# Moving the first weight's low half, batch 1's statistics and its powers in the opening of a Macaron block on one core

## The chip, the cores and the metric

The kernel runs on one core of a Trainium2 chip. The metric is the device time of one execution in microseconds. Each time given is the median of the runs shown, and one further execution was profiled. Engine names: PE is TensorE (its weight loads are PEld), DVE is VectorE, ACT is ScalarE, POOL is GpSimd, SP is SyncE, which here only issues DMAs.

## What is computed

Eight batch elements of 256 rows by 256 columns in fp32 pass a block of three parts. `_layernorm` has no gain and no bias.

```python
x = x + 0.5 * _L0_ffn_ref(_layernorm(x), w_gate, w_up, w_down)   # silu(x Wg) * (x Wu), then Wd; hidden 1024
x = x + _L0_attn_ref(_layernorm(x), gamma, w_qkv, w_out)         # unit-norm rows * gamma, 16 heads, 4 kv heads, rope, causal
x = x + 0.5 * _L0_ffn_ref(_layernorm(x), w_gate, w_up, w_down)
```

## The kernel before

Every fp32 matmul operand is kept as two tensors, a high half (rounded to fp32r, named `..._hi`) and a low half (the difference to it, `..._lo`); a product is three matmuls: high by high, high by low, low by high. The weights come in 12 pieces of 384 or 512 KB into four staging slots in the tensor `probs`. Piece 0 is the first half of the gate weight, 1 the first half of the up weight, 2 and 3 the second halves, 4 and 5 the down weight, 6 to 9 the qkv weight, 10 and 11 the output weight. ACT writes a piece's high half (`split_hi`, L498); DVE (`split_lo`, L672, or L674 for qkv) or, for pieces 4, 5, 10 and 11, POOL (`split_lo`, L341) writes its low half.

All engines run lists of calls written out by hand, one for the opening (batch 0's first feed-forward part and attention, with batch 1's first feed-forward part woven in), one for a loop of six turns, one for the ending. An engine takes its list strictly in order, and semaphores hold it. What matters in the opening:

- SP loads piece i only when the low half of piece i-4 is written (`sp.wait_ge(*lo_done(i - 4))`), in order. Behind piece 9 come two rope tables, the mask, and then piece 10.
- Layer norm: DVE takes `statistics` (L686, L694) and raises `ln_var`; POOL's `powers` (L358, L360, L361, L351) makes the reciprocal root and the shift; ACT's `normal_rows` (L505) writes the normalised rows `xn`; PE transposes them (`x_transposes`, L987); ACT writes the high half (`x_hi`, L512) and DVE the low half (`x_lo`, L727) of the transposed rows `xf_t`.
- Feed-forward runs in pairs of 128-column blocks, four pairs F0 to F3 for each batch. For a pair PE runs `gate` and then `up` (12 matmuls of 256 columns each), ACT `tanh` (L601), DVE `gate_product` (L859) and `up_product` (L867), ACT `hidden_hi` (L609), POOL `hidden_lo` (L435), PE `down`. A `gate` waits for the `gate_product` of the pair before it (one PSUM bank for all gates). Counts in brackets, as `hidden_lo(3)`, are from 0.
- The first `gate` waits for `x_lo` and for the low half of piece 0:

```python
pe.wait_ge(t_lo, turn.at(t_lo, c["ff"]))
if c["F"] < PAIRS and c["F"] % 2 == 0:
    weight(c["F"])
```

- `hidden_hi(n)` waits for `up_product(n)` and for `down(n-2)`. The third `hidden_hi` stands ahead of batch 1's `normal_rows` in ACT's list, the fourth behind it.
- PE opens with `keep_warm` (L973), matmuls on zeros whose result is not used, while the first loads arrive.

Of the kernel before, what the change touches and what calls it, by code (L numbers as in the profile page):

```python
# [85 lines left out]
def build(nc, x, w_gate, w_up, w_down, w_qkv, w_out, gamma, rope, mask, eye, out):  # L86
    ctx = ExitStack()
    with ctx:
        def sb(name, shape, dt=F32, align=32):
            return ctx.enter_context(nc.sbuf_tensor(name, shape, dt, align_bytes=align))  # L90
# [34 lines left out]
        xf_t = [sb(f"xf_t_{s}", [P, KC, SEQ], F32R) for s in ("hi", "lo")]  # L125
# [9 lines left out]
        x2 = sb("x2", [P, NT, DIM])  # L135
# [112 lines left out]
        def stage(i):  # L248
            _, a, n = pieces[i][0].shape
            return probs[:, i % 4].rearrange("p g k -> p (g k)")[:, 0:a * n].rearrange("p (a n) -> p a n", a=a)  # L250
# [77 lines left out]
        def _(pool):  # L328
# [9 lines left out]
            def split_lo(i):  # L338
                pool.wait_ge(w_hi, turn.at(w_hi, i + 1))
                _, dst, _ = pieces[i]  # L340
                nc.gpsimd.tensor_tensor(dst[1], stage(i), dst[0].bitcast(F32), ALU.subtract).then_inc(w_lo_pool, 1)  # L341

            def settle(instruction):

                instruction.then_inc(pool_own, 1)
                c["own"] += 1
                pool.wait_ge(pool_own, turn.at(pool_own, c["own"]))

            def shift_rows():

                nc.gpsimd.tensor_tensor(shift[:], less_mean[:], power_out[:, 0], ALU.mult).then_inc(shift_set, 1)  # L351

            def powers(unit=False):

                pool.wait_ge(ln_var, turn.at(ln_var, c["LN"] + 1))
                if c["LN"]:
                    pool.wait_ge(xn_ready, turn.at(xn_ready, c["LN"]))
                nc.gpsimd.tensor_tensor(power_in[:], mean_var[:, :, 1].unsqueeze(1).broadcast_to([P, 2, NT]), eps_row[:],  # L358
                                        ALU.add)
                settle(nc.gpsimd.tensor_scalar(less_mean[:], mean_var[:, :, 0], -1.0, None, ALU.mult))  # L360
                power = nc.gpsimd.tensor_tensor(power_out[:], power_in[:], exponent[:], ALU.pow)  # L361
                if unit:
                    power.then_inc(ln_pow, 1)
                else:
                    settle(power)
                    shift_rows()
                c["LN"] += 1
# [13 lines left out]
            def row_add(part, t, i):  # L381

                slot = c["Q"] % 2
                pool.wait_ge(rope_mul, turn.at(rope_mul, c["Q"] + 1))
                if part == "ending" and t == 0 and i == 0:
                    pool.wait_ge(x_sent, turn.at(x_sent, 16 + 16 * (BATCH - 2)))

                pool.wait_ge(t_ready, turn.at(t_ready, c["T0"] + (TILE0_DONE[part][i] if t else 0)))
                c_part, s_part = (x[:, slot].rearrange("p h n -> p (h n)") for x in (rope_c, rope_s))
                if i < 2:  # L390
                    c_part, s_part = (x.rearrange("p (j h g f) -> p j h g f", j=2, h=2, g=GROUP) for x in (c_part, s_part))
                    for h, op in enumerate((ALU.subtract, ALU.add)):
                        to = q_rot[:, i, :, :, DH // 2 * h:DH // 2 * h + DH // 2].rearrange("p g j f -> p j g f")
                        last = nc.gpsimd.tensor_tensor(to, c_part[:, :, h], s_part[:, :, 1 - h], op)
                else:
                    c_part, s_part = (x[:, 0:KV_HEADS * DH].rearrange("p (h j f) -> p h j f", h=2, j=KV_HEADS)
                                      for x in (c_part, s_part))
                    for h, op in enumerate((ALU.subtract, ALU.add)):
                        for copy in range(2):
                            last = nc.gpsimd.tensor_tensor(k_rot[:, :, copy, DH // 2 * h:DH // 2 * h + DH // 2],  # L400
                                                           c_part[:, h], s_part[:, 1 - h], op)
                last.then_inc(rope_sum, 1)
                c["Q"] += 1
# [27 lines left out]
            def hidden_lo():  # L431
                slot = c["F"] % 2
                pool.wait_ge(h_hi, turn.at(h_hi, c["F"] + 1))
                pool.wait_ge(dn_done, turn.at(dn_done, c["F"] - 1))
                nc.gpsimd.tensor_tensor(  # L435
                    hid_lo[:, slot].rearrange("p c n -> p (c n)"), hid[:, slot],
                    hid_hi[:, slot].rearrange("p c n -> p (c n)").bitcast(F32),
                    ALU.subtract).then_inc(h_lo, 1)
                c["F"] += 1
# [10 lines left out]

            c["T0"] = -1

            powers(), hidden_lo(), split_lo(4), hidden_lo(), split_lo(5), powers(), hidden_lo(), hidden_lo()
            powers(True), hidden_lo(), split_lo(10), row_add("opening", 0, 0), row_add("opening", 0, 1)
            row_add("opening", 0, 2), row_add("opening", 1, 0), row_add("opening", 1, 1), split_lo(11), hidden_lo()
            pool.wait_ge(x_sent, turn.at(x_sent, 16))
# [199 lines left out]
        def _(dve):  # L656
# [11 lines left out]
            def split_lo(i):  # L668
                dve.wait_ge(w_hi, turn.at(w_hi, i + 1))
                _, dst, k = pieces[i]  # L670
                if k is None:
                    nc.vector.tensor_tensor(dst[1], stage(i), dst[0].bitcast(F32), ALU.subtract).then_inc(w_lo, 1)  # L672
                else:
                    nc.vector.scalar_tensor_tensor(out=dst[1], in0=stage(i), scalar=gamma_sb[:, k:k + 1],  # L674
                                                   in1=dst[0].bitcast(F32), op0=ALU.mult, op1=ALU.subtract
                                                   ).then_inc(w_lo, 1)

            def statistics(src):

                if c["LN"]:  # L680
                    before = turn.apart(dve, shift_set, c["LN"])
                    if turn.now is not None:
                        dve.wait_ge(eye_in, 16)
                    dve.wait_ge(shift_set, before)
                for t in range(NT):
                    last = nc.vector.bn_stats(stats[:, t], src[:, t])  # L686
                last.then_inc(dve_own, 1)
                c["own"] += 1
                value = turn.apart(dve, dve_own, c["own"])
                if turn.now is not None:  # L690
                    dve.wait_ge(eye_in, 16)
                dve.wait_ge(dve_own, value)
                for t in range(NT):
                    last = nc.vector.bn_aggr(mean_var[:, t], stats[:, t])  # L694
                last.then_inc(ln_var, 1)
                c["LN"] += 1

            def first_statistics():
                dve.wait_ge(x_loaded, turn.at(x_loaded, 16 * (c["X"] + 1)))
                statistics(x_in)  # L700
                c["X"] += 1
# [22 lines left out]
            def lo(dst, src, hi):  # L724

                dve.wait_ge(t_hi, turn.at(t_hi, c["T"] + 1))
                nc.vector.tensor_tensor(dst, src, hi.bitcast(F32), ALU.subtract).then_inc(t_lo, 1)  # L727
                c["T"] += 1

            def x_lo(dst):  # L730
                lo(dst[1][:].rearrange("p k s -> p (k s)"), t_bank(c)[:], dst[0][:].rearrange("p k s -> p (k s)"))
# [123 lines left out]
            def gate_product():  # L855

                slot = c["F"] % 2
                dve.wait_ge(th_done, turn.at(th_done, c["F"] + 1))
                nc.vector.scalar_tensor_tensor(out=hid[:, slot], in0=hid[:, slot], scalar=1.0, in1=bank[G_BANK][:],  # L859
                                               op0=ALU.add, op1=ALU.mult).then_inc(gate_used, 1)  # L860

            def up_product():

                slot = c["F"] % 2
                dve.wait_ge(u_ready, turn.at(u_ready, c["F"] + 1))
                dve.wait_ge(gate_used, turn.at(gate_used, c["F"] + 1))
                nc.vector.tensor_tensor(hid[:, slot], hid[:, slot], bank[U_BANK][:], ALU.mult  # L867
                                        ).then_inc(mul_done, 1)
                c["F"] += 1
# [31 lines left out]
            c["T0"] = -1  # L901

            dve.wait_ge(x0_loaded, turn.at(x0_loaded, 16))
            statistics(x2), x_lo(xf_t), split_lo(0), split_lo(1), split_lo(2), split_lo(3), gate_product()
            up_product(), gate_product(), up_product(), gate_product(), up_product(), first_statistics()
            gate_product(), split_lo(6), up_product(), x_lo(xf_t), split_lo(7), ffn_residual(x1_next, x2)
            attention_statistics(), gate_product(), up_product(), unit_shift(), split_lo(8), split_lo(9), x_lo(xa_t)
            gate_product(), up_product()
# [378 lines left out]
```

## Time and profile before

| what | value |
|---|---|
| median of 3 runs | 572.73 us (571.22 to 573.49) |
| the profiled execution, its own time | 571.38 us |
| its span, first to last instruction | 569.6 us |
| busy: PE, PEld, DVE, ACT, POOL | 97%, 92%, 73%, 67%, 66% |
| mean granted TensorE clock | 0.997 of full speed |

The span is 1.8 us shorter than the execution's own time. PE is the busiest engine over the whole span, so a stretch in which PE stands or runs slowly is what can be won or lost.

### The profile page before, as it was taken

The numbers are of one execution on the slowest core, as the hardware profiler recorded it, in microseconds if no ns is written. First come the engines' busy times: TensorE is split into PE (matmuls) and PEld (weight loads), VectorE is DVE, ScalarE is ACT, GpSimd is POOL, SyncE is SP. The second block draws the span as 40 slices with busy tenths as digits, with TensorE's granted clock in tenths as the row PEclk, the third lists the DMA queues.
The fourth block names the chain that finished last, engine by engine and source line by source line (L and its number), as shares of the span: only waits on it lengthen the run. The fifth ranks groups of instructions, "written<-read, shape, count | busy, mean of one in ns | idle before, by whom it ended". The sixth has DMA issues, their size and how long they took to land.

```text
span 569.6 us, 13671 instructions
## 1 busy us (share of the span) xinstructions
PE 552.9 (97%) x4364; PEld 525.7 (92%) x4364; DVE 414.3 (73%) x1207; ACT 379.6 (67%) x1013; POOL 373.1 (66%) x410
## 2 busy tenths in 40 slices
PE   7989999999999999999999999999999999899997
PEld 4978989999999999999999999999999999789997
DVE  4569985769586786769867795868867697698432
ACT  4565973689637993589746896379935897479322
POOL 1748553977569683987759775795839876545422
PEclk9999999999999999999999999999999999999999
DMA  6530000620017000340006200260004400000001
GB/s 201 177 103 2 1 20 1 160 65 20 1 47 192 0 18 18 98 123 0 18 18 167 54 18 0 58 182 0 18 18 112 109 0 0 20 1 2 1 1 38
DMA packets 28090, 29.70 MB, mean 52 GB/s; under 512 B 2976, under 2 KB 25888, under 8 KB 28064
## 3 DMA queue, kind: packets, MB, share of 16 engines
q1 hardware_dynamic: 28064, 29.37, 18.5%
q8 instruction: 14, 0.23, 0.2%
q14 instruction: 12, 0.10, 0.1%
HBM read 8.39 MB, written 2.10 MB: 18 GB/s over the span
## 4 chain that ended last, share of the span: by engine, by line
PE 78%; DVE 7%; POOL 5%; issue 4%; SPq 2%; ACT 2%; DMA 0%; POOLq 0%; ACTq 0%; DVEq 0%
PE bank L978 51%; PE bank L987 9%; PE bank L1116 6%; PE bank L1086 5%; PE bank L1111 3%; PE bank L1082 2%; DVE q_t L753 2%; SPq L295 2%; DVE hid L859 1%; PE bank L973 1%; ACT hid L601 1%; POOL power_out L361 1%; SPq L284 1%; DVE probs L817 1%; DVE rope_s L772 1%
## 5 line engine op out<-in xcount | busy, mean ns | idle before, releaser
L426 POOL TENSOR_TENSOR probs<-probs,inv_sum 128x512 f32<-128x512 f32 (+1 forms) x64 | 94.0, 1470 | 50.9 <-DVE inv_sum L827 50.9
L569 ACT ACTIVATE probs<-probs,neg_max 128x128 f32<-128x128 f32 (+1 forms) x256 | 113.2, 450 | 3.7 <-DVE neg_max L817 3.5
L435 POOL TENSOR_TENSOR hid_lo<-hid,hid_hi 128x512 fp32r<-128x512 f32 x64 | 82.7, 1295 | 37.9 <-ACT hid_hi L609 37.3
L978 PE MATMUL bank<-xf_t_hi,gate_hi 128*128 128x256 f32 x256 | 75.3, 294 | 4.5 <-issue 2.6
L978 PE MATMUL bank<-down_hi,hid_hi 128*128 128x256 f32 x256 | 72.5, 283 | 0.6 <-POOL hid_lo L435 0.6
L978 PE MATMUL bank<-xf_t_hi,up_hi 128*128 128x256 f32 x256 | 72.2, 282 | 0.0
L978 PE MATMUL bank<-xf_t_lo,gate_hi 128*128 128x256 f32 x256 | 72.0, 281 | 0.0
L978 PE MATMUL bank<-xf_t_hi,gate_lo 128*128 128x256 f32 x256 | 71.8, 281 | 0.0
L978 PE MATMUL bank<-xf_t_hi,up_lo 128*128 128x256 f32 x256 | 71.3, 278 | 0.0
L978 PE MATMUL bank<-xf_t_lo,up_hi 128*128 128x256 f32 x256 | 71.3, 278 | 0.0
L978 PE MATMUL bank<-down_hi,hid_lo 128*128 128x256 f32 x256 | 71.2, 278 | 0.0
L978 PE MATMUL bank<-down_lo,hid_hi 128*128 128x256 f32 x256 | 71.2, 278 | 0.0
L601 ACT ACTIVATE hid<-bank 128x512 f32<-128x512 f32 x64 | 38.2, 597 | 46.6 <-PE bank L978 37.3
L859 DVE SCALAR_TENSOR_TENSOR hid<-hid,bank 128x512 f32<-128x512 f32 x64 | 43.7, 682 | 27.8 <-ACT hid L601 27.5
L978 PEld LDWEIGHTS bank<-xf_t_hi,gate_hi 128*128 128x128 f32 x256 | 48.6, 190 | 8.4 <-issue 4.3
L817 DVE CUSTOM_DVE_ANT_0 probs<-bank,mask_sb 128x256 f32<-128x256 f32 (+1 forms) x160 | 55.1, 390 | 1.7 <-PE bank L1086 1.4
L987 PE MATMUL bank<-eye_sb,probs 128*128 128x128 f32 x384 | 51.8, 273 | 0.1
L445 POOL TENSOR_TENSOR o_t_lo<-o_sums,o_t_hi 128x512 fp32r<-128x512 f32 x24 | 31.1, 1295 | 30.6 <-ACT o_t_hi L594 30.6
L569 ACT ACTIVATION_READ_ACCUMULATOR probs<-probs,neg_max 128x1 f32 x256 | 49.9, 195 | 0.0
L978 PEld LDWEIGHTS bank<-down_hi,hid_hi 128*128 128x128 f32 x256 | 48.2, 188 | 1.5 <-POOL hid_lo L435 0.8
L609 ACT ACTIVATE hid_hi<-hid 128x512 fp32r<-128x512 f32 x64 | 39.6, 628 | 14.8 <-PE bank L978 8.2
L978 PEld LDWEIGHTS bank<-xf_t_lo,gate_hi 128*128 128x128 f32 x256 | 48.9, 191 | 0.0
(142 smaller groups left out, 1803.8 us busy)
## 6 DMA issues: line engine op xcount, KB each, us to landing
q_t<-rotated SPq DMA_DIRECT2D x96, 128.0 KB, 2.6
k_t<-rotated_k SPq DMA_DIRECT2D x48, 128.0 KB, 2.6
x_in<-in_x SPq DMA_DIRECT2D x7, 256.0 KB, 2.7
out<-y_out SPq DMA_DIRECT2D x7, 256.0 KB, 2.1
probs<-in_w_qkv SPq DMA_DIRECT2D x4, 384.0 KB, 5.0
probs<-in_w_gate SPq DMA_DIRECT2D x2, 512.0 KB, 6.3
probs<-in_w_up SPq DMA_DIRECT2D x2, 512.0 KB, 6.9
probs<-in_w_down SPq DMA_DIRECT2D x2, 512.0 KB, 5.4
```

What stands on the lines that cost most here:

```text
L426: nc.gpsimd.tensor_tensor(part, part, inv_sum[:, slot].unsqueeze(2).broadcast_to([P, GROUP, keys]), ALU.mult).then_inc(p_done, 1)
L435: nc.gpsimd.tensor_tensor(hid_lo[:, slot].rearrange("p c n -> p (c n)"), hid[:, slot], hid_hi[:, slot].rearrange("p c n -> p (c n)").bitca ...
L445: nc.gpsimd.tensor_tensor(o_t[1][:, t, jp].rearrange("p g s -> p (g s)"), o_sums[:], o_t[0][:, t, jp].rearrange("p g s -> p (g s)").bitcas ...
L569: last = nc.scalar.activation(part, part, ACT.Exp, bias=neg_max[:, slot, g:g + 1], scale=-1.0, accum_out=row_sum[:, slot, g:g + 1])
L601: nc.scalar.activation(hid[:, slot], bank[G_BANK][:], ACT.Tanh, scale=0.5).then_inc(th_done, 1)
L609: nc.scalar.activation(hid_hi[:, slot].rearrange("p c n -> p (c n)"), hid[:, slot], ACT.Copy).then_inc(h_hi, 1)
L817: last = nc.vector.tensor_tensor_reduce(part, bank[S_BANKS[pair]][:, g % 2 * SEQ:g % 2 * SEQ + keys], mask_sb[:, SEQ - keys:SEQ] if masked ...
L859: nc.vector.scalar_tensor_tensor(out=hid[:, slot], in0=hid[:, slot], scalar=1.0, in1=bank[G_BANK][:], op0=ALU.add, op1=ALU.mult).then_inc( ...
L978: last = nc.tensor.matmul(dst, a[x], b[y], start=start and i == 0, stop=stop and i == 2, skip_group_check=shared)
L987: last = nc.tensor.transpose(t_bank(c)[:, i * P:i * P + P], block_in, eye_sb[:])
L1086: last = nc.tensor.matmul(dst, q_t[:, j, g, t * P:t * P + P], k_t[:, j, s, :], start=s == 0, stop=s == 1)
L1116: last = nc.tensor.matmul(bank[O_BANK][:], value_pair(kb, j), p_t[n % 2][s][:, kb], start=kb == 0 and s == 0, stop=kb == t and s == 1)
```

## The change

Three places in the opening's lists change; nothing is added or removed. DVE's list: `split_lo(0)`, the low half of the first gate piece, goes ahead of `x_lo`; `split_lo(3)`, that of the second up piece, goes from ahead of the first `gate_product` to behind the first `up_product`; `first_statistics`, batch 1's, goes ahead by one pair. POOL's list: batch 1's `powers` goes ahead of `split_lo(5)`.

```diff
-            powers(), hidden_lo(), split_lo(4), hidden_lo(), split_lo(5), powers(), hidden_lo(), hidden_lo()
+            powers(), hidden_lo(), split_lo(4), hidden_lo(), powers(), split_lo(5), hidden_lo(), hidden_lo()
...
-            statistics(x2), x_lo(xf_t), split_lo(0), split_lo(1), split_lo(2), split_lo(3), gate_product()
-            up_product(), gate_product(), up_product(), gate_product(), up_product(), first_statistics()
+            statistics(x2), split_lo(0), x_lo(xf_t), split_lo(1), split_lo(2), gate_product(), up_product()
+            split_lo(3), gate_product(), up_product(), first_statistics(), gate_product(), up_product()
```

On DVE, right behind batch 0's statistics (`x` is the loaded batch element, `bank` a PSUM bank, `probs` the staging slots), the difference of the change against before reads:

```order
 L686 BN_STATS stats<-x 128x6 x2
 L694 BN_AGGR mean_var<-stats 128x2 x2
-L727 TENSOR_TENSOR xf_t_lo<-bank,xf_t_hi 128x512
 L672 TENSOR_TENSOR gate_lo<-probs,gate_hi 128x2x512
+L727 TENSOR_TENSOR xf_t_lo<-bank,xf_t_hi 128x512
 L672 TENSOR_TENSOR up_lo<-probs,up_hi 128x2x512
 L672 TENSOR_TENSOR gate_lo<-probs,gate_hi 128x2x512
+L859 SCALAR_TENSOR_TENSOR hid<-hid,bank 128x512
+L867 TENSOR_TENSOR hid<-hid,bank 128x512
 L672 TENSOR_TENSOR up_lo<-probs,up_hi 128x2x512
 L859 SCALAR_TENSOR_TENSOR hid<-hid,bank 128x512
 L867 TENSOR_TENSOR hid<-hid,bank 128x512
```

The first low half now runs ahead of the rows' low part, and the first pair's two products run ahead of the fourth low half.

Further on in DVE's opening, around batch 1's statistics (`x_in` is batch 1's rows), it reads:

```order
-L859 SCALAR_TENSOR_TENSOR hid<-hid,bank 128x512
-L867 TENSOR_TENSOR hid<-hid,bank 128x512
-L859 SCALAR_TENSOR_TENSOR hid<-hid,bank 128x512
-L867 TENSOR_TENSOR hid<-hid,bank 128x512
 L686 BN_STATS stats<-x_in 128x6 x2
 L694 BN_AGGR mean_var<-stats 128x2 x2
+L859 SCALAR_TENSOR_TENSOR hid<-hid,bank 128x512
+L867 TENSOR_TENSOR hid<-hid,bank 128x512
 L859 SCALAR_TENSOR_TENSOR hid<-hid,bank 128x512
```

The statistics stand behind the second pair's products, ahead of the third's (of the four rows taken out, two are the first pair's, shown put in above).

On POOL, around the down weight's low halves (`down_lo`) and batch 1's powers (the four rows that end in `shift`), it reads:

```order
 L341 TENSOR_TENSOR down_lo<-probs,down_hi 128x1024
 L435 TENSOR_TENSOR hid_lo<-hid,hid_hi 128x512
-L341 TENSOR_TENSOR down_lo<-probs,down_hi 128x1024
 L358 TENSOR_TENSOR power_in<-mean_var,eps_row 128x4
 L360 TENSOR_SCALAR less_mean<-mean_var 128x2
 L361 TENSOR_TENSOR power_out<-power_in,exponent 128x4
 L351 TENSOR_TENSOR shift<-less_mean,power_out 128x2
+L341 TENSOR_TENSOR down_lo<-probs,down_hi 128x1024
 L435 TENSOR_TENSOR hid_lo<-hid,hid_hi 128x512 x2
```

The second down piece's low half now stands behind the powers. The lists of PE, ACT and SP are the same.

## Rows read from the trace of the kernel before

**Rows 1.** Timeline, all engines, 7.5 to 12 us: start, duration, engine, line, operation, [idle before].
```profile
7.58 1.04 ACT L498 ACTIVATE gate_hi<-probs 128x1024 fp32r<-128x1024 f32 x1
8.34 0.60 PE L987 MATMUL bank<-eye_sb,xn 128*128 128x128 f32 x4
...
9.61 0.69 DVE L727 TENSOR_TENSOR xf_t_lo<-bank,xf_t_hi 128x512 fp32r<-128x512 f32 x1 [4.98 <-ACT xf_t_hi L512]
10.22 1.21 DVE L672 TENSOR_TENSOR gate_lo<-probs,gate_hi 128x1024 fp32r<-128x1024 f32 x1
11.35 1.22 DVE L672 TENSOR_TENSOR up_lo<-probs,up_hi 128x1024 fp32r<-128x1024 f32 x1
11.37 1.05 ACT L498 ACTIVATE up_hi<-probs 128x1024 fp32r<-128x1024 f32 x1
11.53 0.46 PE L978 MATMUL bank<-xf_t_hi,gate_hi 128*128 128x256 f32 x1 [2.59 <-issue]
```

**Rows 2.** Stretches: busy us (and instructions) of PE, PEld, DVE, ACT, POOL; clock; DMA.
```profile
11.53:15.96 4.43, 4.43 (x25) 4.43 (x26) 4.00 (x4) 1.48 (x2) 0.00 (x0) 0.61 0.59 175
15.96:18.67 2.71, 2.71 (x26) 2.68 (x24) 1.21 (x2) 1.79 (x3) 1.08 (x1) 1.00 1.00 373
```

**Rows 3.** Timeline of POOL, 23 to 31 us.
```profile
23.08 2.40 POOL L341 TENSOR_TENSOR down_lo<-probs,down_hi 128x1024 fp32r<-128x1024 f32 x1
25.45 0.91 POOL L358 TENSOR_TENSOR power_in<-mean_var,eps_row 128x4 f32<-128x4 f32 x1
...
27.73 0.20 POOL L351 TENSOR_TENSOR shift<-less_mean,power_out 128x2 f32<-128x2 f32 x1
...
29.65 1.29 POOL L435 TENSOR_TENSOR hid_lo<-hid,hid_hi 128x512 fp32r<-128x512 f32 x1 [0.50 <-ACT hid_hi L609]
```

**Rows 4.** Timeline of PE, 18 to 32 us.
```profile
18.98 0.36 PE L978 MATMUL bank<-xf_t_hi,gate_hi 128*128 128x256 f32 x1
...
29.11 0.66 PE L987 MATMUL bank<-eye_sb,xn 128*128 128x128 f32 x4 [1.20 <-ACT xn L505]
...
31.02 0.36 PE L978 MATMUL bank<-down_hi,hid_hi 128*128 128x256 f32 x1
```

**Rows 5.** Timeline of ACT, 17 to 35 us.
```profile
17.51 0.60 ACT L601 ACTIVATE hid<-bank 128x512 f32<-128x512 f32 x1
...
26.60 0.63 ACT L609 ACTIVATE hid_hi<-hid 128x512 fp32r<-128x512 f32 x1 [0.59 <-PE bank L978]
27.97 1.09 ACT L505 ACTIVATE xn<-x_in,shift,power_out 128x256 f32<-128x256 f32 x2 [0.74 <-POOL shift L351]
28.96 0.61 ACT L609 ACTIVATE hid_hi<-hid 128x512 fp32r<-128x512 f32 x1
...
34.59 1.05 ACT L498 ACTIVATE out_hi<-probs 128x1024 fp32r<-128x1024 f32 x1
```

**Rows 6.** Timeline of DVE, 25 to 33 us.
```profile
25.22 1.08 DVE L674 SCALAR_TENSOR_TENSOR qkv_lo<-probs,gamma_sb,qkv_hi 128x768 fp32r<-128x768 f32 x1
26.22 0.67 DVE L867 TENSOR_TENSOR hid<-hid,bank 128x512 f32<-128x512 f32 x1
...
31.53 1.01 DVE L674 SCALAR_TENSOR_TENSOR qkv_lo<-probs,gamma_sb,qkv_hi 128x768 fp32r<-128x768 f32 x1
```

**Rows 7.** Timeline of DVE, then of POOL, end of the loop's first turn.
```profile
166.71 0.69 DVE L787 TENSOR_TENSOR rotated_k<-rotated_k 128x512 fp32r<-128x512 f32 x1 [0.87 <-ACT rotated_k L541]
...
160.73 0.22 POOL L360 TENSOR_SCALAR less_mean<-mean_var 128x2 f32<-128x2 f32 x1
...
166.79 0.69 POOL L360 TENSOR_SCALAR less_mean<-mean_var 128x2 f32<-128x2 f32 x1
```

**Rows 8.** Timeline of SP, and the DMA issues: count, KB each, median us to landing.
```profile
27.31 5.59 SPq L267 DMA_DIRECT2D probs<-in_w_out  x2
...
probs<-in_w_out SPq DMA_DIRECT2D x2, 512.0 KB, 4.4
```

**Rows 9.** PE's waits, whole span: us in total, times, longest us.
```profile
PE bank L987 <- ACT xn L505: 2.6, 3, 1.2
```

## The prediction, written before the result was known

> **What bounds the kernel now.** The table of the profile says that PE is busy nearly throughout, so I read PE's own waits first, then the timeline around each wait in the opening, engine by engine. The change touches only the opening, whose end is the start of the loop. Everything behind it runs by semaphores, not by a clock of its own, so a time won there is kept to the end unless a load or another engine takes it back.
>
> In the first 40 us PE stands or drags in three places that the change can reach.
>
> First, the first gate. PE's transposes end at 8.34 + 0.60 = 8.94, its next matmul starts at 11.53, 2.59 us later, with no releaser named [rows 1]. The code names two: `x_lo`, which ends at 9.61 + 0.69 = 10.30, and the low half of piece 0, which ends at 10.22 + 1.21 = 11.43, 0.10 before the matmul. The low half is last, though its high half is there at 7.58 + 1.04 = 8.62. DVE was simply not asked for it.
>
> Second, the clock. The next stretch has a granted clock of 0.61 and takes 4.43 us for the gate and up of pair F0; the same 24 matmuls of F1 take 2.71 us at 1.00 [rows 2]. PE runs at the lower level (1.2 GHz) for most of that stretch after standing for 2.59 us.
>
> Third, batch 1's normalised rows. PE waits 1.20 us for ACT's `xn` at 29.11 [rows 4]; that is the longest wait of its kind in the span [rows 9]. ACT had waited 0.74 us for POOL's shift before it could start [rows 5]. POOL ran `split_lo(5)` from 23.08 to 25.48 and the powers from 25.45 to 27.93 [rows 3].
>
> **The change, part by part.** *The first low half.* It may start when ACT's high half is there, at 8.62 + 0.03 = 8.65, and ends at 9.86. `x_lo` was ready at 9.61. Two low halves start 11.35 - 10.22 = 1.13 apart [rows 1], so `x_lo` starts at 8.65 + 1.13 = 9.78, 0.17 later than before, and ends at 10.47. With the same 0.10 the matmul starts at 10.57. Gain: 11.53 - 10.57 = **0.96 us**.
>
> *The second up piece.* A move of 1.2 us of DVE work behind two products. PE first needs it for the up of F2, which follows the gate that starts at 18.98 [rows 4]. It will be written some 2 us before that, so PE pays nothing; without that cover it would cost up to its 1.22 us. It also releases SP's load of piece 7, some 2 us later than before, whose high half ACT writes just ahead of the `hidden_hi` at 26.60 [rows 5]. I cost that at nothing too.
>
> *Statistics and powers.* In the frame of the old times (shifted as a whole by the first gain), POOL's powers now follow `hidden_lo(1)` at 23.08. Even with the old stretch of 27.93 - 25.45 = 2.48 us they end at 25.56, and ACT is not waiting for them any more: its list has `hidden_hi(2)` ahead, held by PE's first `down` until 26.60 and done at 27.23 [rows 5]. `normal_rows` follows without a gap, overlapping by 0.10 us as its next neighbour does (28.96 against 27.97 + 1.09), at 27.13 instead of 27.97. Gain: **0.84 us** of PE's 1.20 us; 0.36 of the wait is left, since `hidden_hi(2)` is next in line.
>
> *What the moved `split_lo(5)` meets.* It now runs after the powers. Their old 2.48 us hold a `power_in` of 0.91, against 0.20 for the equally small `shift` [rows 3]; without those 0.71 they take 1.77 and end at 24.85, and the split runs from there to 27.3 in the old frame. DVE's `split_lo(6)` is due at 25.22 and reads two SBUF operands, as POOL's split does. Rows show such a pair once the other way round: POOL's `less_mean`, 0.22 us by itself, took 0.69 when it started 0.08 after a DVE operation on two SBUF operands, and ended just behind it [rows 7]. In the powers of batch 1 the same is seen: `power_in` took 0.91 and ended at 26.36, DVE's split at 26.30 [rows 3, 6]. With POOL first the trace has one meeting: the split at 25.22 started 0.26 before POOL's old split ended and took 1.08 against 1.01 for its like at 31.53 [rows 6], 0.07 longer. Lower bound: it isn't held, cost 0. Upper bound: it is held until 0.19 before POOL's end (0.26 - 0.07), here 27.08, so for 1.86 us. I take the hold, since the two rows the other way round are nearest in kind. Behind the split on DVE stands `up_product(3)`: 26.22 becomes 28.08, its end 28.75. That feeds `hidden_hi(3)`, which stood behind `normal_rows` and would start at 28.96 - 0.84 = 28.12; now 28.78. Behind it come `hidden_lo(3)` (29.65 before) and the `down` that started at 31.02, 0.08 after `hidden_lo(3)` ended [rows 3, 4], so PE waits for it one for one. Loss: 28.78 - 28.12 = **0.66 us**.
>
> *The loads.* Piece 9 waits for `split_lo(5)`, now 27.3 instead of 25.48 in the old frame; the rope tables, the mask and piece 10 (27.31) are issued behind it on SP, 1.8 us later. Piece 10 would land at 27.31 + 1.8 + 4.4 = 33.5 [rows 8]. ACT's `split_hi` for it comes at 34.59 - 0.84 + 0.66 = 34.4 [rows 5]. Cost nothing, with 0.9 us of cover.
>
> *The clock.* PE's idle before the gate shrinks from 2.59 to 10.57 - 8.94 = 1.63 us. Lower bound of the gain: the clock falls as before, 0. Upper bound: it stays at 2.4 GHz. Then PE is faster by 4.43 - 2.71 = 1.72 us in that stretch, but ACT takes part of it back: `tanh` of F0 stands behind ACT's fourth high half, which ends at 11.37 + 1.05 = 12.42 [rows 1]. From a `tanh` to the next pair's gate it takes 18.98 - 17.51 = 1.47 us, from a gate to its `tanh` 17.51 - 15.96 = 1.55 us [rows 2, 4, 5]. So the gate of F2 starts at 12.42 + 1.47 + 1.55 + 1.47 = 16.91, against 18.98 - 0.96 = 18.02. Gain **1.11 us**. Rows decide between the two: a standing of 2.59 us had the low clock behind it, one of 1.20 us had not, and 1.63 is nearer to 1.20 [rows 1, 2, 4]. I take the kept clock, with moderate trust.
>
> Sum: 0.96 + 0.84 - 0.66 + 1.11 = 2.25 us. The profiled execution's own time is 571.38, so its counterpart is 569.1. The runs shown have a median 1.35 us higher, 572.73; I expect the same scatter after the change and give the time against the median: 572.73 - 2.25 = 570.5, 0.4% less. A measurement of this kernel can tell about 0.5%, 2.9 us, from no change; this sum is below it.
>
> **The rivals.**
> *The clock falls as before.* For: PE still stands for 1.63 us, and no row shows a standing between 1.20 and 2.59. Sum 1.14, time 571.6.
>
> *DVE is not held.* For: the one row with POOL first shows only 0.07 us. Then the 0.66 isn't lost: with the kept clock 2.91, time 569.8, at the edge of what can be told; with the fallen clock 1.80, time 570.9. The Trainium skill (SBUF — State Buffer, "Who interferes with whom") speaks against this one: a VectorE instruction with two SBUF inputs and a GpSimd instruction that reads SBUF exclude each other, and whichever comes first keeps the shared ports for the whole of its run. By that rule the sum keeps the loss. The rows with DVE first agree with it (0.69 for 0.22); the row with POOL first agrees only if the ports come free 0.19 us before POOL's recorded end.
>
> *Slower: DVE is passed over.* POOL's `hidden_lo(2)` follows `split_lo(5)` at once, for 1.29 us. If it gets the operands ahead of DVE's waiting split, the hold lasts until 27.3 + 1.3 - 0.2 = 28.4, 3.1 us in all, and the loss is 0.66 + 1.3 = 1.93. With the clock falling as it does in the profile of before, 0.96 + 0.84 - 1.93 = -0.13: the kernel is 0.1 us slower, 572.9. It decides from a hold of 3.0 us on (0.96 + 0.84 + 1.20 of slack behind the split). Against it: no row shows an operation passed over like this.
>
> *The start isn't won.* If PE waited for something else than the low half (the row names no releaser), 0.96 and the clock's 1.11 fall away; 0.84 - 0.66 leaves 0.2 us, time 572.5. Against it: the 0.10 between the end of the low half and the matmul.
>
> **How the numbers follow.** Clock kept and DVE held, my forecast: 0.38. Kept and not held: 0.19. Falls and held: 0.23. Falls and not held: 0.11. Passed over: 0.04. Start not won: 0.05. Against the profile's own time these reach from 568.5 to 571.5, against the median from 569.8 to 572.9. Which of the two bases the next runs have is not known, so the range takes 568.6 to 572.3; it leaves out part of the slow cases and the lowest end. Faster by over 0.5%: half of the kept-and-not-held case, which ends right at that bound, and a little of the forecast through the scatter, 0.15. Slower by over 0.5%: none of the cases by itself; 0.03 for something that I don't see. Within 0.5%: 0.82.
>
> **What would show it.** The first gate matmul at 10.6 us, right behind `x_lo`. The granted clock of the 2.7 us behind it: 1.00, or about half. Batch 1's transposes with a wait of 0.4 us or less, for `xn`, and `xn` right behind `hidden_hi`. `split_lo(6)` on DVE as one row of some 2.9 us that ends with POOL's second down split, and a wait of PE for `hidden_lo` ahead of the last `down` of batch 0; if the row takes 1.0 us the hold was wrong. The prediction is wrong if the gate of F2 starts later than 18.0, if PE waits longer than before at the third transposes (a late piece 10 on ACT would do that), or if the loop's first matmul doesn't come earlier by the sum.

## The result: 0.4% faster, with the two largest waits shortened

| what | before | changed kernel |
|---|---|---|
| median of 18 runs each | 572.72 us (571.22 to 573.62) | 570.37 us (569.01 to 571.83) |
| the profiled execution, its own time | 571.38 us | 569.74 us |
| its span | 569.6 us | 567.9 us |

The ratio is 0.9957 with a 95% interval of 0.995 to 0.9965: 2.35 us of the medians, against the 2.25 us of the sum. The two profiled executions differ by less, 1.64 us.

The timeline of all engines, 7.5 to 12 us, of the changed kernel answers to [rows 1]:

```profile
7.04 2.31 PE L973 MATMUL bank<-o_sums 128*128 128x512 f32 x5
...
8.55 1.23 DVE L672 TENSOR_TENSOR gate_lo<-probs,gate_hi 128x1024 fp32r<-128x1024 f32 x1 [4.03 <-ACT gate_hi L498]
...
9.19 0.60 PE L987 MATMUL bank<-eye_sb,xn 128*128 128x128 f32 x4
...
9.83 0.60 ACT L512 ACTIVATE xf_t_hi<-bank 128x512 fp32r<-128x512 f32 x1 [1.31 <-PE bank L987]
...
10.46 0.69 DVE L727 TENSOR_TENSOR xf_t_lo<-bank,xf_t_hi 128x512 fp32r<-128x512 f32 x1 [0.68 <-ACT xf_t_hi L512]
...
11.20 0.38 PE L978 MATMUL bank<-xf_t_hi,gate_hi 128*128 128x256 f32 x1 [1.41 <-DVE xf_t_lo L727]
```

The low half is taken as soon as ACT's high half is there, and the gate now starts behind `x_lo`, a releaser that the profile names. But the transposes start at 9.19 instead of 8.34, because PE's opening fill took longer: the last eleven of its twelve matmul rows took 6.90 us instead of 6.05. In both profiles these rows first follow each other at 0.86 us and later at 0.43; the faster pace begins at about 4.9 us before and at 6.6 in the changed kernel. The factor of two suggests TensorE's two clock levels, but the profile gives a granted clock of 1.00 on both sides of the step, so that the clock is behind it is not shown. So the gate starts at 11.20, only 0.33 earlier, though PE stands 1.41 us instead of 2.59.

The stretches from the first gate to the second, and from there to the gate of F2 (columns as in [rows 2]):

```profile
11.20:14.62 3.42, 3.16 (x25) 2.96 (x25) 3.09 (x4) 2.55 (x4) 0.00 (x0) 1.00 0.93 255
14.62:17.73 3.11, 2.97 (x24) 2.80 (x25) 2.51 (x4) 2.10 (x3) 1.54 (x1) 1.00 0.85 262
```

The granted clock is 1.00 (2.4 GHz) behind the gate, where it was 0.61. Both stretches together take 6.53 us; before it was 18.98 - 11.53 = 7.45 [rows 2, 4].

PE's timeline from the gate of F2 to the last `down` of batch 0, against [rows 4]:

```profile
17.73 0.36 PE L978 MATMUL bank<-xf_t_hi,gate_hi 128*128 128x256 f32 x1
...
27.06 0.66 PE L987 MATMUL bank<-eye_sb,xn 128*128 128x128 f32 x4 [0.36 <-ACT xn L505]
28.00 0.39 PE L978 MATMUL bank<-down_hi,hid_hi 128*128 128x256 f32 x1 [0.29 <-POOL hid_lo L435]
...
29.52 0.36 PE L978 MATMUL bank<-down_hi,hid_hi 128*128 128x256 f32 x1
```

The wait at batch 1's transposes is 0.36 instead of 1.20 us. The next-to-last `down` now starts 0.94 behind the transposes, waiting for POOL's `hidden_lo`; before it was 0.41 behind those at 29.11, without a wait, by the row of the kernel before:

```profile
29.52 0.36 PE L978 MATMUL bank<-down_hi,hid_hi 128*128 128x256 f32 x1
```

In the changed kernel POOL, DVE and ACT, each from its own timeline, show why:

```profile
23.60 2.40 POOL L341 TENSOR_TENSOR down_lo<-probs,down_hi 128x1024 fp32r<-128x1024 f32 x1
26.09 1.85 POOL L435 TENSOR_TENSOR hid_lo<-hid,hid_hi 128x512 fp32r<-128x512 f32 x1
28.15 1.29 POOL L435 TENSOR_TENSOR hid_lo<-hid,hid_hi 128x512 fp32r<-128x512 f32 x1 [0.20 <-ACT hid_hi L609]
```

```profile
24.01 2.81 DVE L674 SCALAR_TENSOR_TENSOR qkv_lo<-probs,gamma_sb,qkv_hi 128x768 fp32r<-128x768 f32 x1
26.74 0.67 DVE L867 TENSOR_TENSOR hid<-hid,bank 128x512 f32<-128x512 f32 x1
```

```profile
25.39 0.63 ACT L609 ACTIVATE hid_hi<-hid 128x512 fp32r<-128x512 f32 x1 [0.58 <-PE bank L978]
25.92 1.08 ACT L505 ACTIVATE xn<-x_in,shift,power_out 128x256 f32<-128x256 f32 x2
27.45 0.63 ACT L609 ACTIVATE hid_hi<-hid 128x512 fp32r<-128x512 f32 x1 [0.44 <-DVE hid L867]
...
29.89 0.94 ACT L498 ACTIVATE qkv_hi<-probs,gamma_sb 128x768 fp32r<-128x768 f32 x1 [0.50 <-DMA probs<-in_w_qkv]
```

DVE's split takes 2.81 us for 1.01 of work: it starts 0.41 behind POOL's split and ends at 26.82. If its 1.01 us ran in one piece, it began at 25.81, which is 0.19 before POOL's recorded end of 26.00. POOL's next operation in turn takes 1.85 us instead of 1.29, as it starts while DVE's split runs. The hold works both ways.

From the first gate to the last `down`, the profiled pair won 0.33 (first gate), 0.92 (to the gate of F2) and 0.80 (to batch 1's transposes: 9.33 us against 10.13), and lost 0.53 and 0.02 at the two `down`s: 1.50 us. The loop's first statistics, which I take as the end of the opening, start at 90.83 instead of 92.34, the same 1.5 us earlier, so nothing is lost or won between.

PE's waits over the whole span, against [rows 9]:

```profile
PE bank L987 <- ACT xn L505: 1.8, 3, 1.1
...
PE bank L978 <- DVE xf_t_lo L727: 1.4, 1, 1.4
...
PE bank L978 <- POOL hid_lo L435: 0.9, 2, 0.6
```

### The profile page after: what moved, and what is told of

The parts are those of the page before. It is cut to its first block, busy times and chain, and to the rows that moved or that the text cites. A ratio compares the mean times of both kernels' runs of the same rounds, so it can differ in the third digit from the quotient of the medians.

```text
span 567.9 us, 13671 instructions
## 1 busy us (share of the span) xinstructions
PE 552.7 (97%) x4364; PEld 524.6 (92%) x4364; DVE 416.1 (73%) x1207; ACT 379.5 (67%) x1013; POOL 373.7 (66%) x410
## 4 chain that ended last, share of the span: by engine, by line
PE 78%; DVE 7%; SPq 5%; issue 3%; ACT 3%; POOL 2%; DMA 1%; POOLq 0%; ACTq 0%; DVEq 0%
PE bank L978 52%; PE bank L987 9%; PE bank L1116 6%; PE bank L1086 5%; SPq L295 3%; PE bank L1111 3%; DVE q_t L753 2%; PE bank L1082 2%; SPq L284 2%; DVE hid L859 1%; PE bank L973 1%; ACT hid L601 1%; DMA q_t<-rotated 1%; DVE probs L817 1%; DVE rope_s L772 1%
## 5 line engine op out<-in xcount | busy, mean ns | idle before, releaser
L978 PEld LDWEIGHTS bank<-down_lo,hid_hi 128*128 128x128 f32 x256 | 48.3, 189 | 0.6
```

The costliest lines, as they stand in the source:

```text
L978: last = nc.tensor.matmul(dst, a[x], b[y], start=start and i == 0, stop=stop and i == 2, skip_group_check=shared)
```

## The experiments

Eight more kernels were run, and three kernels were profiled once more. Ratios are against runs of the kernel before that were taken along with each, with 95% intervals, so a ratio need not be the quotient of two medians shown here. Diffs are against the kernel that each heading names.

| run | runs | median us | ratio |
|---|---|---|---|
| a_low_first | 11 | 571.34 | 0.998 (0.9971 to 0.9989) |
| b_powers | 11 | 572.07 | 0.9995 (0.9986 to 1.0004) |
| c_fill | 11 | 572.01 | 0.9997 (0.9988 to 1.0006) |
| d_no_hold | 5 | 570.26 | 0.9962 (0.9949 to 0.9976) |
| e_no_powers | 11 | 570.96 | 0.9969 (0.996 to 0.9978) |
| f_fill | 5 | 570.35 | 0.9959 (0.9946 to 0.9973) |
| g_dve5 | 5 | 569.78 | 0.9953 (0.994 to 0.9966) |
| h_both | 6 | 570.05 | 0.9953 (0.994 to 0.9967) |

### The low half alone (a_low_first, against before)

```diff
-            statistics(x2), x_lo(xf_t), split_lo(0), split_lo(1), split_lo(2), split_lo(3), gate_product()
+            statistics(x2), split_lo(0), x_lo(xf_t), split_lo(1), split_lo(2), split_lo(3), gate_product()
```

> The kernel before with one edit: split_lo(0) ahead of x_lo on DVE; the second up piece, the statistics and the powers stay. My theory (the first gate waits for the low half, and the shorter standing keeps the clock): the first gate matmul right behind x_lo, about 1 us earlier for the same start of the transposes, granted clock 1.00 behind it, batch 1's transposes still with a wait of about 1.2 us; 0.96 + 1.11 = 2.1 us faster at most, median near 571. Rival (the clock falls in most runs all the same): 1.0 us faster, median near 571.7, granted clock about half in the first gate. Rival (the move of the second up piece is what counts, since DVE still has four low halves in a row here): the first products come late and the gate of F2 starts less than 1 us earlier than before.

Measured: 0.2% less. Here the transposes start at 8.34 as before, and PE's timeline has the first, the second and the third gate:

```profile
10.48 0.38 PE L978 MATMUL bank<-xf_t_hi,gate_hi 128*128 128x256 f32 x1 [1.54 <-DVE xf_t_lo L727]
...
14.79 0.36 PE L978 MATMUL bank<-xf_t_hi,gate_hi 128*128 128x256 f32 x1 [1.30 <-DVE hid L859]
...
17.95 0.36 PE L978 MATMUL bank<-xf_t_hi,gate_hi 128*128 128x256 f32 x1
```

The first gate comes 1.05 us earlier. The clock is kept, and yet the gate of F2 is only 1.03 earlier: the kept clock's time is spent in a wait of 1.30 us for `gate_product`. DVE's timeline names what is ahead of it:

```profile
12.83 1.22 DVE L672 TENSOR_TENSOR up_lo<-probs,up_hi 128x1024 fp32r<-128x1024 f32 x1
13.96 0.68 DVE L859 SCALAR_TENSOR_TENSOR hid<-hid,bank 128x512 f32<-128x512 f32 x1
```

The first product is queued straight behind the fourth low half, that of the second up piece.

### Statistics and powers alone (b_powers, against before)

```diff
-            powers(), hidden_lo(), split_lo(4), hidden_lo(), split_lo(5), powers(), hidden_lo(), hidden_lo()
+            powers(), hidden_lo(), split_lo(4), hidden_lo(), powers(), split_lo(5), hidden_lo(), hidden_lo()
...
-            up_product(), gate_product(), up_product(), gate_product(), up_product(), first_statistics()
+            up_product(), gate_product(), up_product(), first_statistics(), gate_product(), up_product()
```

> The kernel before with the other half of the change alone: batch 1's statistics one pair earlier on DVE, its powers ahead of split_lo(5) on POOL; the low halves stay in the old order. My theory: the first gate and the low clock behind it as before, the wait at batch 1's transposes down from 1.20 to about 0.36 us (0.84 won), DVE's split_lo(6) as one row of about 2.8 us that ends some 0.8 us behind POOL's down split, hidden_lo(2) and hidden_lo(3) late, 0.55 to 0.66 lost; in all 0.2 to 0.3 us faster, near 572.4, not to be told from before. Rival (the hold costs nothing since it lies beside other work): 0.84 us faster, near 571.9.

Measured: a change that can't be told from none. PE's timeline has both halves of it, with the gate of F2 at 18.94:

```profile
28.22 0.66 PE L987 MATMUL bank<-eye_sb,xn 128*128 128x128 f32 x4 [0.35 <-ACT xn L505]
29.17 0.38 PE L978 MATMUL bank<-down_hi,hid_hi 128*128 128x256 f32 x1 [0.29 <-POOL hid_lo L435]
```

From F2 to the transposes 9.28 us instead of 10.13, 0.85 won; from there to the `down` 0.95 instead of 0.41, 0.54 lost; DVE's split takes 2.81 us here too. In this order nearly two thirds of the gain are taken back within a microsecond of it.

### The clock alone (c_fill, against before)

```diff
-            keep_warm(6), x_transposes("ff"), gate(), up(), gate(), up(), gate(), up(), gate(), up(), down(), down()
+            keep_warm(6), x_transposes("ff"), keep_warm(2), gate(), up(), gate(), up(), gate(), up(), gate(), up(), down(), down()
```

> The kernel before, with two more matmuls on zeros on PE between batch 0's transposes and the first gate, no other edit: the result isn't changed, only PE's standing is filled. My theory (the clock falls because of PE's standing of 2.59 us): the first gate matmul where it was, the granted clock 1.00 behind it, the gate of F2 about 1.1 us earlier, median near 571.6. Rival (the clock does not depend on this standing, or ACT and DVE would take the gain back): low clock in the first gate as before, or clock kept and the gate of F2 no earlier, median as before, 572.7.

Measured: the clock is kept in all 11 runs, and the time is the same as before. PE's timeline:

```profile
8.77 1.88 PE L973 MATMUL bank<-o_sums 128*128 128x512 f32 x4
11.52 0.36 PE L978 MATMUL bank<-xf_t_hi,gate_hi 128*128 128x256 f32 x1 [0.87 <-issue]
...
15.57 0.36 PE L978 MATMUL bank<-xf_t_hi,gate_hi 128*128 128x256 f32 x1 [1.07 <-DVE hid L859]
...
18.69 0.36 PE L978 MATMUL bank<-xf_t_hi,gate_hi 128*128 128x256 f32 x1
```

PE is faster behind the gate and then waits 1.07 us for the same `gate_product` behind four low halves. The gate of F2 is 0.29 earlier, not 1.1.

### The hold taken off the product (d_no_hold, against the change)

```diff
-            gate_product(), split_lo(6), up_product(), x_lo(xf_t), split_lo(7), ffn_residual(x1_next, x2)
+            gate_product(), up_product(), split_lo(6), x_lo(xf_t), split_lo(7), ffn_residual(x1_next, x2)
```

> The changed kernel with split_lo(6) moved on DVE from ahead of up_product(3) to behind it. My theory (DVE's split is held by POOL's, up_product(3) stands behind it, and PE's downs wait for what follows): up_product(3) right behind gate_product(3) but for PE's up; split_lo(6) then starts at about 24.7 with POOL's down split and is still held to its end, but only the load of piece 10 stands behind it; hidden_hi(3) directly behind normal_rows. hidden_lo(2) is still late where DVE's split runs when POOL reaches it. If hidden_lo(3) alone sets PE's loss, 0.55 us faster than the changed kernel, 569.8; if hidden_lo(2), held in its turn by DVE's split, sets it, no more than 0.1 us faster. Rival (the loss lies elsewhere): no change in the start of the last down of batch 0.

Measured: no difference from the change (the intervals overlap almost wholly). DVE, then POOL, then PE, each in its own timeline:

```profile
24.30 0.69 DVE L867 TENSOR_TENSOR hid<-hid,bank 128x512 f32<-128x512 f32 x1
24.90 2.23 DVE L674 SCALAR_TENSOR_TENSOR qkv_lo<-probs,gamma_sb,qkv_hi 128x768 fp32r<-128x768 f32 x1
```

```profile
23.91 2.41 POOL L341 TENSOR_TENSOR down_lo<-probs,down_hi 128x1024 fp32r<-128x1024 f32 x1
26.42 3.10 POOL L435 TENSOR_TENSOR hid_lo<-hid,hid_hi 128x512 fp32r<-128x512 f32 x2
```

```profile
27.38 0.66 PE L987 MATMUL bank<-eye_sb,xn 128*128 128x128 f32 x4 [0.36 <-ACT xn L505]
28.32 0.39 PE L978 MATMUL bank<-down_hi,hid_hi 128*128 128x256 f32 x1 [0.28 <-POOL hid_lo L435]
```

`up_product` is no longer held, and PE's loss stays as it was. So the path is not the product's: the split, held by POOL, still runs when POOL comes to `hidden_lo`, and the first of these takes 1.84 us instead of 1.29 (the row shows two, together 3.10).

The profiled execution of this kernel had lost the clock (0.62 in the 4.44 us behind its first gate). It shows the third combination: the new order with the old clock takes 18.05 - 10.56 = 7.49 us to the gate of F2, no less than before.

### All but the powers (e_no_powers, against the change)

The edit of b_powers taken back; the low half first and the second up piece behind the first products stay.

```diff
-            powers(), hidden_lo(), split_lo(4), hidden_lo(), powers(), split_lo(5), hidden_lo(), hidden_lo()
+            powers(), hidden_lo(), split_lo(4), hidden_lo(), split_lo(5), powers(), hidden_lo(), hidden_lo()
...
-            split_lo(3), gate_product(), up_product(), first_statistics(), gate_product(), up_product()
+            split_lo(3), gate_product(), up_product(), gate_product(), up_product(), first_statistics()
```

> The kernel before with the first low half ahead of x_lo and the second up piece behind the first pair's products; statistics and powers stay. The run with the low half alone was 1.1 us faster, and its second gate waited 1.30 us for the first product, which stood behind four low halves on DVE. My theory now (the move of the second up piece, which I had costed at nothing, is what lets the kept clock be used): the second gate no longer waits more than 0.3 us for the product, the gate of F2 up to 1 us earlier than with the low half alone at the same start of the transposes, 1.9 to 2.1 us faster than before, near 570.3. Rival (the second up piece's move is worth nothing, and the rest of the change's gain comes from the powers): as with the low half alone, 1.1 us faster, near 571.2.

Measured: 0.9969, or 1.8 us less, between the theory's 1.9 to 2.1 and the rival's 1.1. The transposes wait 1.22 us again. PE's timeline has the first, the second and the third gate:

```profile
11.12 0.38 PE L978 MATMUL bank<-xf_t_hi,gate_hi 128*128 128x256 f32 x1 [1.41 <-DVE xf_t_lo L727]
...
14.75 0.36 PE L978 MATMUL bank<-xf_t_hi,gate_hi 128*128 128x256 f32 x1 [0.50 <-DVE hid L859]
...
17.88 0.36 PE L978 MATMUL bank<-xf_t_hi,gate_hi 128*128 128x256 f32 x1
```

From the first gate to that of F2 it takes 6.76 us, against 7.47 in a_low_first, from which this kernel differs by the second up piece's move alone. The second gate still waits 0.50 us for the product, more than the 0.3 expected. The two ratios' intervals overlap, so between those two the profiles speak, not the times.

### More fill, and piece 5 on VectorE (f_fill, g_dve5, h_both, against the change)

```diff
-            keep_warm(6), x_transposes("ff"), gate(), up(), gate(), up(), gate(), up(), gate(), up(), down(), down()
+            keep_warm(4), x_transposes("ff"), keep_warm(2), gate(), up(), gate(), up(), gate(), up(), gate(), up(), down(), down()
```

This is f_fill. In g_dve5 the low half of piece 5 goes from POOL's list to DVE's, ahead of the last `gate_product` of batch 0 and of `split_lo(6)`:

```diff
-        ON_POOL = [i for i in range(W_GATE_UP, W_ALL) if pieces[i][2] is None]
+        ON_POOL = [i for i in range(W_GATE_UP, W_ALL) if pieces[i][2] is None and i != 5]
...
-            powers(), hidden_lo(), split_lo(4), hidden_lo(), powers(), split_lo(5), hidden_lo(), hidden_lo()
+            powers(), hidden_lo(), split_lo(4), hidden_lo(), powers(), hidden_lo(), hidden_lo()
...
-            gate_product(), split_lo(6), up_product(), x_lo(xf_t), split_lo(7), ffn_residual(x1_next, x2)
+            split_lo(5), gate_product(), split_lo(6), up_product(), x_lo(xf_t), split_lo(7), ffn_residual(x1_next, x2)
```

h_both has both edits.

> The changed kernel, with two of the six matmuls on zeros at the opening moved from ahead of batch 0's transposes to behind them; nothing else. The result isn't changed. My theory: in the changed kernel the transposes stand behind the matmuls on zeros, and start 0.8 us later where the clock rises late (9.19 against 8.34 us), so the first gate starts anywhere from 10.5 to 11.2 us; here the transposes start when the rows are ready, at about 7.6, the first gate right behind the low halves at about 10.4 in every run, and the clock is kept in every run. Spread of the runs under 2 us, median 0.5 to 1.0 us below the changed kernel's 570.4. Rival (the spread and the rest come from elsewhere, and the clock falls since fewer of the matmuls lie ahead): same median or slower.

> The changed kernel with piece 5's low half taken from POOL to DVE, behind batch 1's statistics. My theory: it is POOL's down split that holds DVE's split_lo(6), and that one then holds POOL's hidden_lo(2), for which PE's third down waits. With the down split gone from POOL, split_lo(6) takes about 1.0 us instead of 2.8, hidden_lo(2) 1.3 instead of 1.85, the third down follows the transposes after 0.41 instead of 0.94, and piece 9's load goes out some 3 us earlier. 0.5 us faster than the changed kernel, near 569.9. Rival (DVE has no room there: the split on DVE delays gate_product(3), or is itself held by hidden_lo(1) and holds the powers): no faster than the changed kernel.

> The changed kernel with both of the last two edits: two matmuls on zeros behind the transposes, and piece 5's low half on DVE. If both theories hold their gains add: 1.0 to 1.5 us faster than the changed kernel, near 569.0, 0.6% below the kernel before. If either is wrong, no more than the other alone.

Measured: all three beat the kernel before, and none can be told from the change, so the 0.5 us or more that each was expected to win did not show in the times. g_dve5 takes the hold away: its `down` starts 0.41 us behind the transposes, as before the change, without a wait:

```profile
26.85 0.66 PE L987 MATMUL bank<-eye_sb,xn 128*128 128x128 f32 x4 [0.35 <-ACT xn L505]
27.26 0.36 PE L978 MATMUL bank<-down_hi,hid_hi 128*128 128x256 f32 x1
```

f_fill starts the gate at 10.57, but its gate of F2 comes at 17.58, because ACT waited 0.70 us for the third piece to land, by ACT's timeline:

```profile
10.78 1.07 ACT L498 ACTIVATE gate_hi<-probs 128x1024 fp32r<-128x1024 f32 x1 [0.70 <-DMA probs<-in_w_gate]
```

h_both had no such wait on that piece. Its PE timeline:

```profile
10.49 0.38 PE L978 MATMUL bank<-xf_t_hi,gate_hi 128*128 128x256 f32 x1 [0.43 <-DVE xf_t_lo L727]
...
13.64 0.36 PE L978 MATMUL bank<-xf_t_hi,gate_hi 128*128 128x256 f32 x1
...
16.80 0.36 PE L978 MATMUL bank<-xf_t_hi,gate_hi 128*128 128x256 f32 x1
```

Its opening ends 2.73 us earlier than before (89.61 against 92.34), its span only 1.3. That sent me to the loop's first turn.

### Three kernels profiled once more (i_after_again, j_both_again, k_before_again)

No edit: the change, h_both and the kernel before.

> The changed kernel, profiled once more. The question is the loop's first turn, measured from the first row of VectorE's statistics on x_in to the next such row one turn later: 66.97 us before and 66.90 in the first profile of the changed kernel, but 68.21 in the kernel with fill work and piece 5 on VectorE, whose opening ended 1.22 us earlier. Theory A, the time won in the opening is given back because the turn starts earlier against something that doesn't move: then the turn takes 66.9 here again to within 0.2 us for an opening that ends near 90.8, and it grows by the time by which the opening ends earlier than that. Theory B, the first turn's restacking transfers vary from one execution to the next whatever the opening does: then the turn's length can lie anywhere from 66.9 to 68.2 here as well.

> The kernel with two fill products between the transposes and the first gate and with piece 5's low half on VectorE, profiled once more. Its first profile had an opening that ended at 89.61 us and a first turn of 68.21 us, with PE waiting 2.0 us for the restacked q_t. Theory A (given back to something that doesn't move): 68.2 again to within 0.3 us, the second turn starting near 157.8. Theory B (varies between executions): the turn can be as short as 66.9, and then the span is up to 1.3 us shorter than 568.3.

> The kernel before, profiled once more. Its opening ended at 92.34 us and its first turn took 66.97. Theory A: 66.9 to 67.2 again, since the opening ends late. Theory B: anywhere from 66.9 to 68.2, with the longer turns going along with a longer wait of PE for the restacked q_t.

| profiled execution | opening ends | first turn | span |
|---|---|---|---|
| before, first and second | 92.34, 92.61 | 66.97, 68.01 | 569.6, 571.2 |
| change, first and second | 90.83, 90.57 | 66.90, 67.32 | 567.9, 568.0 |
| h_both, first and second | 89.61, 89.55 | 68.21, 67.32 | 568.3, 567.1 |

Theory A falls: the turn's length doesn't follow the opening. SP's timeline of the two profiles of the kernel before shows what goes with it (start, duration, the queue, line, tiles, count):

```profile
104.67 1.26 SPq L284 DMA_DIRECT2D k_t<-rotated_k  x2
105.98 3.07 SPq L295 DMA_DIRECT2D q_t<-rotated  x4
```

```profile
104.97 2.83 SPq L284 DMA_DIRECT2D k_t<-rotated_k  x2
107.84 2.57 SPq L295 DMA_DIRECT2D q_t<-rotated  x4
```

In each of the 13 profiles of this case SP's issue takes 0.4 to 1.6 us longer than usual in this turn, between 102 and 109 us: sometimes at the second `k_t`, sometimes at a `q_t`. The three longest turns (67.96 to 68.21) are among the four in which it fell on `k_t`. The turn's length differs by up to 1.3 us between executions, whatever the kernel; of the 1.6 us between the two profiles of the kernel before it makes 1.04, the opening 0.27. That the slow issue is what lengthens the turn is likely, since PE's waits for the restacked `q_t` grow with it (over the whole span, 0.6 us in the first of these two profiles, 2.0 in the second), but it wasn't tried, and why SP is slow there is open.

## Why the prediction was right, and where its steps were not

**The first low half: 0.96 us, confirmed.** With the transposes at the old time the first gate was at 10.48 (a_low_first), forecast 10.57; the rival in which the start isn't won falls. In the changed kernel's own profile it was at 11.20, because the opening fill ended 0.85 later. The sum had no term for that, and it can go either way: in the ten profiles with the whole fill ahead of them the transposes start between 8.1 and 9.2 us.

**The second up piece, costed at nothing: this step failed.** It looked at what the move costs, not at what it frees. The clock's 1.11 us took ACT's `tanh` as the only limit behind a faster PE; in the old order DVE's fourth low half is a second one, and the move removes it. The sum counted on that without saying so. Whether DVE would be the limit in the new order was not worked out, so that it isn't was luck: in the changed kernel the third low half and the `tanh` end together, at 12.54 + 1.22 = 13.76 and 13.17 + 0.58 = 13.75. The time from the first gate to the gate of F2 shows that neither the clock nor the new order does much without the other (0.28 us at most):

| | clock falls | clock kept |
|---|---|---|
| old order | 7.45 (before), 7.53 (b) | 7.17 (c), 7.47 (a) |
| new order | 7.49 (d) | 6.53 (change), 6.76 (e), 7.01 (f), 6.57 (g), 6.31 (h) |

The prediction added up its 16.91 for the gate of F2 from the end of ACT's fourth high half, 12.42. In the change's own profile that half ended later, because `x_hi` stands ahead of it in ACT's list and waited for the late transposes. ACT's timeline has the half and the `tanh` behind it:

```profile
12.22 1.05 ACT L498 ACTIVATE up_hi<-probs 128x1024 fp32r<-128x1024 f32 x1
13.17 0.58 ACT L601 ACTIVATE hid<-bank 128x512 f32<-128x512 f32 x1
```

From 12.22 + 1.05 = 13.27 the prediction's three steps give 17.76, and the gate came at 17.73 (in the second profile 17.45 and 17.46). So the clock's term was right in kind and, counted from the high half, in size. Between the two gates only 0.92 instead of 1.11 is seen, as the first gate came 0.63 later than forecast and the high half 0.85. The term belongs to the clock and the moved piece together. That piece's move is worth 0.89 us: from the start of the transposes to the end of the opening, e_no_powers takes 82.10 us and a_low_first 82.99.

**Statistics and powers: 0.84, confirmed.** 0.80 in the change, 0.85 in b_powers, with 0.36 and 0.35 us of the wait left against 0.36 forecast; `xn` follows `hidden_hi` directly.

**The hold: right in size, wrong in path.** It lasted 2.81 - 1.01 = 1.80 us against 1.86, and was released 0.19 before POOL's recorded end, as worked out. The rival without a hold and the one in which DVE is passed over both fall. But the 0.66 was put on `up_product`, `hidden_hi(3)`, `hidden_lo(3)` and the last `down`. It was paid one `down` earlier, through `hidden_lo(2)`, which POOL starts while DVE's split is running: 0.53 us. That POOL would be held in return was not asked, and that the two paths cost nearly the same is luck. The sign given for the hold, a row that ends with POOL's split, doesn't fit the prediction's own sum, by which it ends 0.8 us behind it; 0.82 was measured. By the Trainium skill (SBUF — State Buffer, "Who interferes with whom") the shared ports are locked exclusively for VectorE and GpSimd; the traces agree in both directions, 2.81 us for 1.01 on VectorE and 1.85 for 1.29 on GpSimd behind it.

**The loads: nothing, confirmed.** ACT waited 0.50 us for piece 9 at 29.89, with 1.77 us to spare ahead of the next `tanh`. PE's wait at the third transposes, named as a sign of a late piece 10, is 1.07 us in both profiles of the pair.

**The clock: kept, as forecast.** The mean granted clock was 1.0 in 17 of the change's 18 runs. Where a profile shows PE standing for 2.59 us ahead of the gate, the clock fell in every run of that kernel in the experiments (before 46, b 11). Of the kernels that stood 1.41 to 1.86 us in their profiles, 3 of 51 runs fell (a mean of 0.997); of those that stood 0.43 to 0.87, none of 23. The forecast was 1.63 us. How long PE stands depends on the transposes, since the low half ends at its own time: 1.86 us where they started at 8.10 (d_no_hold, where the clock fell), 1.54 at 8.34 (a_low_first), 1.41 at 9.19 (the change). The rival "falls as before" thus comes true in single executions. That one run of the change has 570.44, in the middle of the others.

**The sum.** 2.25 forecast; 1.50 at the end of the opening in the profiled pair, 1.64 in its own times, 2.35 in the medians. By its own last sign, a loop that starts earlier by the sum, the prediction missed in this pair (1.51 us). What is missing is mostly the late transposes: the sum lets them start at the same moment in both kernels, and in this pair they start 0.85 later in the changed one. Counted from their start, the opening takes 84.00 and 83.99 us in the two profiles of the kernel before and 81.64 and 81.69 in those of the change, 2.36 and 2.30 us less. The same count gives 1.01 us for a_low_first (82.99), 0.19 for b_powers (83.81) and 1.90 for e_no_powers (82.10), close to what their ratios give: 1.1, 0.3 and 1.8. The fill ahead of the transposes is the same in both kernels, so I take its end for scatter between executions; two profiles of each are few to show it.

## What to carry to other kernels

A step that costs nothing may still be what another step's gain depends on: after pricing a faster engine, follow each of its consumers to the next thing that it would wait for, on every engine, and see whether another edit of the same change removes it. When an operation on VectorE with two SBUF operands meets one on GpSimd, follow the hold through to the next operation on both engines, not to the held one alone. A single pair of profiles here is uncertain by 1.3 us in the loop's first turn and by 1.1 us in the opening fill, which the change doesn't touch. Count a gain from a point that lies behind such scatter, here the start of the transposes, and take the whole from the medians of several runs.

## What the runs showed of the hardware that was not expected

The hold passes on: POOL's split delays DVE's by 1.80 us, whose late run delays POOL's next by 0.56 us. The opening fill doubles its pace at a moment that differs between executions, so that the same eleven rows took 6.05 or 6.90 us; TensorE's clock is the likely reason, but the granted clock reads 1.00 there throughout. Fill matmuls between the transposes and the first gate kept the clock in all 11 runs and won nothing that could be measured in the times: VectorE was the next limit (a wait of 1.07 us for its product). And SP's slow issue in the loop's first turn takes up to 1.6 us, at a place that varies.
